# Graph-attention layer on one core: query rows as three bf16 parts, a ring of 40 places, unrolled edge programs

### What is the reference?

```python
q, k, v = h @ Wq, h @ Wk, h @ Wv                      # per node, float32
scores = einsum('ehd,ehd->eh', q[edge_dst], k[edge_src]) / sqrt(32)
m = segment_max(scores, edge_dst)
ex = exp(scores - m[edge_dst])
denom = segment_sum(ex, edge_dst)
agg = segment_sum(ex[:, :, None] * v[edge_src], edge_dst)
o = (agg / denom).reshape(N, 256) @ Wo
```

### Which lines change?

- The query rows are split in the prepare phase into three bf16 parts whose sum is the float32 row (ScalarE rounds the first part, VectorE subtracts, GpSimd makes the second and third). A block's rows take 384 floats instead of 264; `expand` is three bf16 products that accumulate, with the one-hot matrix in bf16.
- The ring has 40 places instead of 48; the gather of a quad waits for the step 40 places earlier.
- The edge programs of TensorE, ScalarE and VectorE are written out for all 52 turns instead of a hardware loop.
- The first four blocks of the output phase's input rows are loaded at the end of the edge phase; the row vectors are loaded at the start of the output phase; the last clearing of semaphores is merged with the one before it.

```diff
-SLOTS = 3 * GROUP
+SLOTS = 40
+RING_QUADS = SLOTS // 4
+QS = 3 * D // 2
...
 # prepare_phase, POOL
+            def low_parts(b):
+                pool.wait_ge(q_rest, b + 1)
+                nc.gpsimd.tensor_copy(m.QB(b, 1), rest_of(b)).then_inc(q_mid, 1)
+                pool.wait_ge(q_mid, b + 1)
+                nc.gpsimd.tensor_tensor(m.QB(b, 2), rest_of(b), m.QB(b, 1), ALU.subtract).then_inc(q_low, 1)
...
             for b in range(3, NB):
                 base(b)
+                if b - 3 < TAIL:
+                    low_parts(b - 3)
...
                 nc.gpsimd.indirect_dma_start(
                     out=FIRST[:, j, :], out_offset=None, in_=m.kv_d[:, :],
                     in_offset=bass.IndirectOffsetOnAxis(ap=m.SRC[:, j:j + 1], axis=0)).then_inc(first_in, 16)
+                if j >= 2 and j % 2 == 0:
+                    low_parts(TAIL + j // 2 - 1)
 # prepare_phase, ACT and DVE
-                nc.scalar.activation(m.QA[:, b * AW + AW:b * AW + AW + D], PP[:, u, 2 * D:3 * D], ACT.Copy)
+                nc.scalar.activation(m.QB(b, 0), PP[:, u, 2 * D:3 * D], ACT.Copy)
...
+            def rest(b):
+                dve.wait_ge(mk_copied, b + 1)
+                if b >= TAIL:
+                    dve.wait_ge(xb_made, b)
+                else:
+                    need(dve, q_low, b - 2)
+                nc.vector.tensor_tensor(rest_of(b), PP[:, b % 2, 2 * D:3 * D], m.QB(b, 0), ALU.subtract).then_inc(q_rest, 1)
 # edge_phase
-    OHT = take(2 * 8 * P).rearrange("p (h j e) -> p h j e", h=2, j=8)
+    OHT = take(8 * P, BF16).rearrange("p (h j e) -> p h j e", h=2, j=8)
...
+            sp.wait_ge(stepped, (TURNS - 1) * GROUP)
+            for b in range(4):
+                for ring, source, signal in zip(first, (m.qs_d, m.xn_d, m.xb_d), (m.q_in, m.n_in, m.xb_in)):
+                    sp.dma_start(ring[:, b, :], source[b * P:(b + 1) * P, :]).then_inc(signal[b], 16)
...
-            def turn(i, k, u):
+            def turn(i):
                 for q in range(QUADS):
-                    if i >= 3:
-                        pool.wait_ge(stepped, (i - 3) * GROUP + 4 * q + 4)
+                    need(pool, stepped, i * GROUP + 4 * q + 4 - SLOTS)
...
-                ins = nc.tensor.matmul(PQ[:, q % 2, j * D:(j + 1) * D], OHT[:, q // 2, 4 * (q % 2) + j, :],
-                                       m.QA[:, ds(start, D)], start=True, stop=True)
+                for k in range(3):
+                    ins = nc.tensor.matmul(PQ[:, q % 2, j * D:(j + 1) * D], OHT[:, q // 2, 4 * (q % 2) + j, :],
+                                           m.QA[:, ds(start + k * (D // 2), D // 2)].bitcast(BF16), start=(k == 0), stop=(k == 2))
...
-            single_turns(pe, turn)
+            for i in range(TURNS + 2):
+                turn(i)
```

More of the change, by code:

```diff
@@ L43 @@
 DIGIT = 16
+Q_FREE = 30
+OUT_ROWS = 32 * KVW
+OUT_AT = 13632
+ROWS_AT = 12600
+SEARCH_AT = 22920
 X2_EARLY = 40
@@ L96, in __init__ @@
     def __init__(self, m):
-        take = Carver(m.arena, 27000)
+        take = Carver(m.arena, SEARCH_AT)
         self.hits, self.steps = (take(4 * (DIGIT - 1)).rearrange("p (r k) -> p r k", r=4) for _ in range(2))
@@ L166, in prepare_phase @@
     PASSED = take(SROWS * NB).rearrange("p (r b) -> p r b", r=SROWS)
-    DROW, SROW, KEY, MASK, MASK2 = (by_step(take(SROWS * P)) for _ in range(5))
-    DINT, SINT = (by_step(take(SROWS * P, I32)) for _ in range(2))
-    RELB = by_step(take(SROWS * P // 2, BF16))
+    tail = Carver(m.QA, (Q_FREE + 1) * QS)
+    DROW, SROW, KEY, MASK, MASK2 = (by_step(tail(SROWS * P)) for _ in range(5))
+    DINT, SINT = (by_step(tail(SROWS * P, I32)) for _ in range(2))
+    RELB = by_step(tail(SROWS * P // 2, BF16))
     EN = by_step(take(SROWS * 3))
-    G = by_step(take(SROWS * 3 * GROUP))
+    G = by_step(tail(SROWS * 3 * GROUP))
+    assert tail.at <= (NB + 1) * QS
     REF = by_step(take(SROWS * 4))
@@ L183, in prepare_phase @@
     MK, MV, KV = (pair(n) for n in (D, D, KVW))
-    QM, XB = three(D), three(D)
+    QM, XB, QR3 = three(D), three(D), three(D)
+    BETA = take(D)
     XT = pair(D).rearrange("p u (k t) -> p u k t", k=2)
@@ L384, in base @@
                     pool.wait_ge(xb_out[b % 3], b // 3 * 16)
-                nc.gpsimd.tensor_tensor(XB[:, b % 3, :], X[:, b, :], m.rows[:, 1, :], ALU.add).then_inc(xb_made, 1)
+                nc.gpsimd.tensor_tensor(XB[:, b % 3, :], X[:, b, :], BETA, ALU.add).then_inc(xb_made, 1)
+            def low_parts(b):
[3 more added lines that the diff above has]
+                nc.gpsimd.tensor_tensor(m.QB(b, 2), rest_of(b), m.QB(b, 1), ALU.subtract).then_inc(q_low, 1)
             for r in range(SROWS):
@@ L496, in _ @@
                 for k in range(3 * s, 3 * s + 3):
-                    if k < 9:
+                    if k < len(behind):
                         load_behind(k)
@@ L515, in products @@
                 need(pe, taken, b - 1)
+                if g == 1:
+                    need(pe, q_rest, b - 1)
                 if g == 2:
@@ L784, in _ @@
                     pairs()
+                if 0 <= s - 2 < TAIL:
+                    rest(s - 2)
                 if 0 <= s - 3 < TAIL:
@@ L790, in _ @@
             for b in range(TAIL, NB):
+                rest(b)
                 key_tops(b)
@@ L848, in edge_phase @@
         hot_t = [sem(f"e_hott{h}") for h in range(2)]
-        kv_in = [sem(f"e_kv{k}") for k in range(3 * QUADS)]
+        kv_in = [sem(f"e_kv{k}") for k in range(RING_QUADS)]
         chunk_in = [sem(f"e_chunk{u}") for u in range(3)]
@@ L873, in turns @@
                 turn(i, i // 3, i % 3)
[L875 to L890, removed]
         def at_most(i, last):
@@ L902, in bank, with ring_quad, quad, landed @@
             return nc.s_assert_within(v * BANK, 0, 2 * BANK, skip_runtime_bounds_check_because="made modulo 3")
-        def quad(u, q):
-            return RING[:, u * GROUP + 4 * q:u * GROUP + 4 * q + 4, :]
+        def ring_quad(i, q):
+            return (i * QUADS + q) % RING_QUADS
+        def quad(i, q):
+            return RING[:, 4 * ring_quad(i, q):4 * ring_quad(i, q) + 4, :]
+        def landed(i, q):
+            r = ring_quad(i, q)
+            return 64 * ((i * QUADS + q) // RING_QUADS + (1 if r >= QUADS else 0))
         def before(k, u, n):
@@ L958, in _ @@
             turns(sp, turn)
+            rows = Carver(m.arena, OUT_ROWS)
+            first = [rows(4 * D).rearrange("p (u c) -> p u c", u=4) for _ in range(3)]
+            last = (TURNS - 1) * GROUP % SLOTS
+            assert OUT_ROWS >= (last + GROUP) * KVW and rows.at <= SLOTS * KVW
+            sp.wait_ge(stepped, (TURNS - 1) * GROUP)
+            for b in range(4):
+                for ring, source, signal in zip(first, (m.qs_d, m.xn_d, m.xb_d), (m.q_in, m.n_in, m.xb_in)):
+                    sp.dma_start(ring[:, b, :], source[b * P:(b + 1) * P, :]).then_inc(signal[b], 16)
         @block.gpsimd
         def _(pool):
-            def turn(i, k, u):
+            def turn(i):
                 for q in range(QUADS):
-                    if i >= 3:
-                        pool.wait_ge(stepped, (i - 3) * GROUP + 4 * q + 4)
+                    need(pool, stepped, i * GROUP + 4 * q + 4 - SLOTS)
                     pool.sem_inc(passed, 1)
@@ L1084, in _ @@
                 hots_t(0, q)
-            single_turns(act, turn)
+            for i in range(TURNS + 2):
+                turn(i)
             act.wait_ge(stepped, STEPS)
             act.wait_ge(shut, STEPS)
-            nc.scalar.activation(m.QA[:, NB * AW:(NB + 1) * AW], PA[:, (NB - 1) % 3 * BANK:(NB - 1) % 3 * BANK + AW],
+            nc.scalar.activation(m.QA[:, NB * QS:NB * QS + AW], PA[:, (NB - 1) % 3 * BANK:(NB - 1) % 3 * BANK + AW],
                                  ACT.Copy).then_inc(shut, 1)
@@ L1111, in scatter, with mark @@
                 nc.tensor.matmul(PA[:, ds(bank(v % 4), AW)], OH[:, q // 2, 4 * (q % 2) + j, :],
-                                 m.arena[:, ds(place + (4 * q + j) * KVW + D, AW)], start=False, stop=False, skip_group_check=True)
-            def mark(c, place, q, j, v):
+                                 RING[:, (c * GROUP + 4 * q + j) % SLOTS, D:KVW], start=False, stop=False, skip_group_check=True)
+            def mark(c, q, j, v):
                 need(pe, shut, c * GROUP + (4 * q + j))
@@ L1135, in slot @@
                 following = [None, None]
-                ahead = 2 if grow and sums and sums[2] == 0 else 1
+                ahead = 2 if grow and sums and sums[1] == 0 else 1
                 if grow:
@@ L1143, in slot @@
                     if sums:
-                        keep_busy(fill * (12 if sums[2] == 0 and j == 0 else 1))
+                        keep_busy(fill * (12 if sums[1] == 0 and j == 0 else 1))
                         scatter(*sums, j, to[j])
@@ L1206, in turn @@
                 c = i - 1
-                old, new = third(i, 2, GROUP * KVW), third(i, 1, GROUP * KVW)
                 grow = [(i, 2), (i, 3)] if k_part else [None, None]
```

(90 more changed lines are left out.)

43 lines of the change are left out of this document (24 added, 19 removed).

### What does the profiler show before the change?

One profiled execution on the slowest core, in us unless ns is written; L12 is line 12 of the kernel. 1 busy time (PEld: TensorE's weight loads), 2 busy tenths in 40 slices (PEclk: granted clock), 3 DMA queues, 4 the chain that ended last, 5 costly groups with the idle time before them and its releaser, 6 DMA issues. The chain is left out here.

```text
span 1880.2 us, 34917 instructions
## 1 busy us (share of the span) xinstructions
PE 1680.2 (89%) x6917; PEld 1058.4 (56%) x6918; DVE 1373.1 (73%) x2648; ACT 1088.6 (58%) x2759; POOL 1007.3 (54%) x1104
## 2 busy tenths in 40 slices
PE   6999996899999999999999999999999899729997
PEld 3444443555555555555555555555556588626765
DVE  5756535988888888888888888888888679961111
ACT  3344443566666666666666666666666589912121
POOL 4111125767666667666666766666666044414432
PEclk9999998999999999999999999999999999959999
DMA  7565567787777777888887777877777069722111
GB/s 231 190 209 184 181 218 252 230 241 236 230 231 229 231 234 232 233 233 233 237 233 236 232 231 229 232 232 234 231 234 210 19 191 246 216 77 62 54 48 33
DMA packets 215275, 374.91 MB, mean 199 GB/s; under 512 B 33761, under 2 KB 139466, under 8 KB 215162
## 3 DMA queue, kind: packets, MB, share of 16 engines
q0 software_dynamic: 70592, 232.25, 42.2%
q1 hardware_dynamic: 140522, 139.01, 24.1%
q10 hardware_dynamic: 4080, 2.76, 0.5%
HBM read 311.06 MB, written 63.65 MB: 199 GB/s over the span
## 5 line engine op out<-in xcount | busy, mean ns | idle before, releaser
L968 POOL DMA_INDIRECT arena<-kv_rows,source x816 | 798.0, 978 | 360.7 <-issue 217.8
L1111 PE MATMUL PACC<-arena 128*128 (+1 forms) x1664 | 577.0, 428 | 7.8 <-DVE PACC L1329 0.8
L1097 PE MATMUL PQ<-block_rows,arena 128*128 x1664 | 510.7, 397 | 56.4 <-DVE arena L1255 49.2
L1018 ACT ACTIVATE block_rows<-PACC x832 | 319.8, 384 | 362.8 <-PE PACC L1117 304.9
L1097 PEld LDWEIGHTS PQ<-block_rows,arena 128*128 128x128 f32 x1664 | 300.6, 192 | 111.6 <-issue 69.4
L1111 PEld LDWEIGHTS PACC<-arena 128*128 128x128 f32 x1664 | 253.5, 189 | 52.3 <-issue 42.0
L1269 DVE TENSOR_TENSOR arena<-arena,PSM 128x1056 f32<-128x1056 f32 x208 | 259.2, 1247 | 28.7 <-PE PSM L1175 28.7
L1255 DVE TENSOR_TENSOR arena<-PQ,arena 128x1024 f32<-128x1024 f32 x208 | 254.0, 1221 | 23.1 <-DVE w_project L1309 14.8
L521 PE MATMUL PP<-w_project,arena 128*128 128x512 f32 x588 | 264.2, 599 | 0.1
L1261 DVE TENSOR_REDUCE w_project<-arena 128x32 f32<-128x1024 f32 x208 | 252.0, 1212 | 0.0
L1117 PEld LDWEIGHTS PACC<-arena 1*128 1x128 bf16 x832 | 75.3, 90 | 281.5 <-issue 281.5
(11 more groups left out here) (269 smaller groups left out, 1983.5 us busy)
## 6 DMA issues: line engine op xcount, KB each, us to landing
arena<-rel_rows SPq DMA_DIRECT2D x104, 256.0 KB, 4.8
arena<-kv_rows,source POOLq DMA_INDIRECT x832, 3.8
kv_rows<-arena SPq DMA_DIRECT2D x49, 260.0 KB, 2.0
w_project<-chunk_tables SPq DMA_DIRECT2D x52, 132.0 KB
xn_rows<-arena SPq DMA_DIRECT2D x49, 128.5 KB, 3.9
xn_rows<-arena SPq DMA_DIRECT2D x49, 128.0 KB, 1.9
mix_v_rows<-arena SPq DMA_DIRECT2D x49, 128.0 KB, 2.0
mix_k_rows<-arena SPq DMA_DIRECT2D x49, 128.0 KB, 2.0
```

The source lines that it names most:

```text
L968: nc.gpsimd.indirect_dma_start(out=RING[:, u * GROUP + j, :], out_offset=None, in_=m.kv_d[:, :], in_offset=bass.IndirectOffsetOnAxis(ap=m. ...
L1018: nc.scalar.activation(m.QA[:, ds(w // 4, AW)], PA[:, ds(bank(w % 4), AW)], ACT.Copy).then_inc(shut, 1)
L1097: ins = nc.tensor.matmul(PQ[:, q % 2, j * D:(j + 1) * D], OHT[:, q // 2, 4 * (q % 2) + j, :], m.QA[:, ds(start, D)], start=True, stop=True)
L1111: nc.tensor.matmul(PA[:, ds(bank(v % 4), AW)], OH[:, q // 2, 4 * (q % 2) + j, :], m.arena[:, ds(place + (4 * q + j) * KVW + D, AW)], start ...
```

### What were the times without the change?

| what | value |
|---|---|
| time, median of 3 runs | 1874.2 us (1873.39 to 1877.23) |
| the profiled execution: its own time, its span | 1881.9 us, 1880.2 us |
| busy in the span: PE, DVE, ACT, POOL | 1680.2, 1373.1, 1088.6, 1007.3 us |
| edge phase, first to last of its work | about 306 to 1490 us |
| VectorE waiting for TensorE, 400 to 1400 us (44 turns): L1287, L1329, L1269 | 48.4, 33.7, 24.2 us |
| gather of one step (L968): mean on GpSimd, median from issue to landing | 978 ns, 3.8 us |
| last gather of the prepare phase issued; first work of the edge phase | 293.6 us; 306.0 us |

### What was expected?

The edge phase, 52 turns of some 22.6 us, was taken to set the outcome, with VectorE waiting mostly for TensorE. Minus 10, plus 4, minus 3.5, minus 2 gave 1874.2 - 11.5, about 1862 us; range 1802 to 1892.

### What happened to the run time?

The edit cost 8.1% of the run time.

The changed kernel takes 2031.6 us (median of four runs, 2015.4 to 2036.0), the kernel before 1875.7 us beside it: a ratio of 1.0815, 95% interval 1.0763 to 1.0867. The profiled execution of the changed kernel, the fastest of the four, spans 2013.4 us, 133.2 us more than the 1880.2 us of before.

| stretch | before | after | difference |
|---|---|---|---|
| start to first gather of the edge phase | 306.7 us | 322.4 us | +15.7 |
| first gather to first mark | 37.4 us | 36.0 us | -1.4 |
| first to last mark (52 turns of scattering) | 1154.4 us | 1272.8 us | +118.4 |
| last mark to the end | 381.7 us | 382.2 us | +0.5 |

A forecast was written before the change was run, and what follows sets the result against it.

The forecast's parts named there:

- The step that gave the turn as 22.4 us: Edge phase: shorter expansions less new gather waits make a turn 22.4 us, winning 52 times 0.2, 10 us.
- the mechanism: Ring eight places shorter: fourth quad's gathers land 8.3 us after the mark, needed after 7.0; VectorE waits over 1 us.
- The step that valued the expansion alone at turns of 21.0 us, 80 us less in all: Edge phase: lighter TensorE expansions end VectorE's waits; alone, turns of about 21.0 us and some 80 us off.
- the 0.1 to 0.19 us that were forecast: TensorE's expansion: three bf16 products take about 0.35 us against float32's 0.53, saving this per step, 2 to 3 us per turn.
- The two waits of VectorE that were to vanish: Edge phase: VectorE's waits before the value weighting and the rescale, 0.8 us for the latter, should vanish.
- The smaller terms: Around the edge phase: late splits plus 4 us, earlier output rows minus 3.5, one barrier less minus 2, unrolled programs nothing.
- The prepare phase was to grow by 4 us: Prepare phase: seven late pairs of splits between GpSimd's first gathers add 4 us.
- The written-out programs: Unrolled edge programs: nothing either way expected; fetch stalls were one way to some 20 us more and 1893 us.
- The early output rows and the dropped barrier: Output phase and end: earlier output rows minus 3.5 us, one barrier less minus 2 us.

### Why was the prediction wrong?

The forecast was 1862 us, a little faster; the kernel takes 2031.6 us.

**The main cause is the ring of 40 places, made worse by a clock that falls in the waits it makes.** The ring holds the gathered key and value rows; a place is free again when TensorE has summed its values and a one-column product, the mark, has said so. With 48 places put back, and three bf16 products kept (the third reading the second part again), the kernel took 1878.9 us; with 40 places and the float32 expansion 1954.6 us, in a single run; with 48 places and the float32 expansion 1868.2 us. By these times the shorter ring costs some 86 us with the float32 expansion (1868.2 to 1954.6) and some 144 us with the bf16 one: 152.7 us (1878.9 to 2031.6), less the 8.5 us by which the edge phase's first gather starts earlier in the kernel with 48 places, for it leaves out one subtraction of the split (313.9 instead of 322.4 us).

**The step that gave the turn as 22.4 us failed.** The prediction had the mechanism: eight places less are half a turn of lead, so gathers land late and VectorE waits for them. It mis-sized it. For a quad, four gathered steps, it put 3.8 us, the median of all gathers, between the fourth issue and the landing, 8.3 us in all from the mark, and expected a wait of somewhat over 1 us at the fourth quad of a turn and less at the third, 1.4 us together (22.4 against 21.0 us). Measured: the third quad waits, 2.8 us per turn with little left at the others. In the turn of the changed kernel from 800 to 826 us the wait ends 9.9 us after the mark and 5.35 us after the fourth issue (816.01 to 821.36), while VectorE was ready 7.4 us after the mark; the landing is the term that was too small, by 1.6 us. Where the trace has the landings of a third quad, one turn later, its four gathers took 5.0 to 5.9 us, those of the fourth quad before it 3.5 to 3.8; in the kernel before, gathers took 3.2 to 6.3 us, so the spread around the median could be seen. The third quad's gathers are issued just as two 256 KB copies of relative rows, from which ScalarE makes one-hot matrices, are started (811.58 and 812.72); that these delay it is read from the trace and was not tried by itself. From first to last mark a turn takes 24.5 us (1272.8 / 52) instead of 22.2 (1154.4 / 52); between 400 and 1400 us, away from the ends of the phase, it is 25.1 us instead of 22.6, the figure that the forecast of 22.4 started from.

**What the prediction left out is TensorE's clock.** It spoke of VectorE's wait, not of what TensorE does meanwhile, and so put the clock at nothing. In the same turn TensorE, which waits for the late multiply, was busy 0.69 of the 2 us behind it (822 to 824 us), and the granted clock then stood at 0.50 for over 6 us. Marks came later, and the wait of VectorE's rescale of the accumulators, which needs the marks, rose from 0.77 to 1.53 us per turn (33.7 us in 44 turns, 61.3 in 40). With 14 filling products at the place of TensorE's wait the clock from 400 to 1400 us rose from 0.92 to 0.97, the rescale's wait fell to 0.64 us per turn, and the kernel took 1980.0 us, some 52 us less, with the gathers as late as without them. The Trainium skill, "TensorE: Matmul & The Clock Gate", HAM oscillation, describes a kernel that falls to the lower clock at each of its waits for a transfer, of about 3 to 5 us each. The rows here show the same fall, 0.50 behind the wait and 1.00 ahead of it, but with shorter waits of TensorE, 1.29 and 0.47 us in this turn. From 400 to 1400 us the float32 expansion with 40 places kept 0.99, and the bf16 one with 48 places 0.98. So it takes the short ring and the lighter expansion together to bring the clock down to 0.92, and the 58 us by which the ring costs more with the bf16 expansion (144 against 86) are close to what the filling products gave back.

**The step that valued the expansion alone at turns of 21.0 us, 80 us less in all, needed another change.** An expansion holds TensorE 0.42 us instead of 0.53, so 0.11 us less, the lower end of the 0.1 to 0.19 us that were forecast. The two waits of VectorE that were to vanish, for the value weighting and the rescale, were 24.2 and 33.7 us in 44 turns, which is 1.3 us per turn and some 68 us in all, not 80. But with 48 places the bf16 kernel was no faster than the float32 one (1878.9 and 1868.2 us): ScalarE waited 63.3 us of 1000 for copies of the relative rows, against 23.7 with the float32 expansion, and TensorE's marks 39.1 us for ScalarE against 3.0. With a second pair of buffers for those rows it took 1812.1 us, at 21.0 us per turn between 400 and 1400 us, and the two waits were gone; the same buffers gave the float32 kernel only 6 us (1868.2 to 1862.3). So the step holds only together with these buffers, which the change doesn't have.

**The smaller terms.** The prepare phase was to grow by 4 us, for the splits between the first gathers; its end moved from 306.7 to 322.4 us. The changed kernel's timeline of GpSimd shows where (columns as in a timeline; L423 are the first gathers, L1002 the edge phase's):

```profile
287.13 0.98 POOL L423 DMA_INDIRECT arena<-kv_rows,source  x1 [1.42 <-DMA kv_rows<-arena]
...
313.59 0.98 POOL L423 DMA_INDIRECT arena<-kv_rows,source  x1 [0.15 <-issue]
...
322.45 0.95 POOL L1002 DMA_INDIRECT arena<-kv_rows,source  x1 [7.88 <-POOLq L2002]
```

The gathers wait for the stores of the key and value rows and start at 287.13 instead of 274.49 us. From the first to the last of them they take 26.5 us instead of 19.1: the part that was foreseen, but 7.4 us instead of 4. One new wait upstream is VectorE's for GpSimd's split, 11.4 us from 90 to 260 us. Without the split, in the float32 kernel with 48 places, the edge phase's first gather starts at 304.5 us. The written-out programs were taken as worth nothing: with them the float32 kernel with 48 places needs 1141.4 us from first to last mark instead of 1154.4. The early output rows and the dropped barrier were taken as worth 5.5 us together. The output phase's first product does start 1.7 us behind the last mark instead of 3.6, but the stretch from that mark to the end was 381.7 us before and 382.2 us after, so nothing of it reaches the time; where it is lost stays open.

### What carries over to other kernels?

Size a ring by the time from the release of a place to its next use in the steady order of the work, with the wake, the issues and the landing of that very transfer at that point of the turn, not the median of all; here half a turn of lead less cost some 86 us by itself. A wait that leaves TensorE idle is paid twice when the clock falls behind it, as it did here only with the lighter product; look at the granted clock of windows of a few microseconds. What one engine is relieved of shows in the time only when the next limits go as well: the same three products were worth nothing with one pair of buffers for the relative rows and some 50 us (1862.3 to 1812.1 us) with two.

### What was not expected of the hardware?

In the turn looked at, the granted clock fell to 0.50 although TensorE's longest single wait was 1.29 us: between two waits, of 1.29 and 0.47 us, it had only short products to do. In the kernel before, its two waits of a turn, 0.80 and 0.87 us, stood apart from each other and left the clock at 1.00. Three bf16 products of 256 columns, each with a weight load of its own, held TensorE 0.42 us up to the mark behind them, 0.14 us each; twelve of 264 columns, each with a weight load too, ran 0.11 us apart.
